# The same instructions in another order on every engine, x tiles loaded ahead of the gate weights

### Which function is being tuned?

```python
# layer 0 (t_emb = cond): 64 steps in time, 16 states x 512 channels
xr, gate = jnp.split(x @ W_in.T, 2, axis=-1)
xc = silu(causal_conv4(xr + t_emb) + b_conv)
xn = layernorm(xc) * ln_g + ln_b
Bm, Cm, dt = jnp.split(xn @ W_xproj.T, 3, axis=-1)
Ad = 1.0 + tanh(dt @ W_dt.T + b_dt) * 0.01 * -tanh(A_log)
Bd = Bm * minimum(norm(xn), 1.0)
h = clip(h * Ad_t + Bd_t * xn_t, -10, 10); y_t = C_t . h     # for each t
x = x + ((y + D * xn) * silu(gate)) @ W_out.T
# layer 1 (styles s1, s2 = halves of cond): 16 heads of 16
z = layernorm(x * s1)
q, k = z @ Wq.T * q_dc, z @ Wk.T * k_dc
v = z @ Wv.T * v_dc * s2
out = softmax(q k^T * scale) v
x = x + out @ Ww.T * w_dc + v @ Wu.T * u_dc
```

### Which lines change?

The calls are the same, but for keep_busy: its products go from 24, 10, 2, 10, 1 to 24, 5, 4, 1, 2. The lists of all five engines are reordered and the bank table follows. The diff, cut to its core:

```diff
-            load_x(0, 1, "ld_x0"); load_win(); load_cols(); load_x(1, 2, "ld_x1"); load_wx(); load_gate()
-            load_rows(); load_x(2, TPC, "ld_x2"); load_d(); load_l1(); load_out(); load_x(TPC, NT, "ld_x3")
+            load_x(0, 1, "ld_x0"); load_win(); load_cols(); load_x(1, 2, "ld_x1"); load_wx(); load_rows()
+            load_x(2, TPC, "ld_x2"); load_gate(); load_d(); load_l1(); load_x(TPC, NT, "ld_x3"); load_out()
...
 TensorE, the first calls
-            keep_busy(0, 24); project_in(0); project_in(1); fold_dt(); project_gate(0); project_gate(1); fold_norm()
-            transpose_xc(0); project_in(2); project_bc(0); project_gate(2); project_in(3); transpose_xc(1)
-            project_bc(1); project_gate(3); turn_bc(0); keep_busy(1, 10); project_in(4); weights(0); project_in(5)
-            spread(0, 0); project_in(6); project_bc(2); turn_bc(1); transpose_xc(2); spread(0, 1); project_in(7)
+            keep_busy(0, 24); project_in(0); project_in(1); fold_dt(); keep_busy(1, 5); fold_norm(); project_in(2)
+            transpose_xc(0); project_in(3); project_bc(0); project_gate(0); project_bc(1); transpose_xc(1)
+            project_gate(1); project_gate(2); keep_busy(2, 4); turn_bc(0); transpose_xc(2); project_in(4)
+            project_in(5); weights(0); project_in(6); spread(0, 0); turn_bc(1); project_bc(2); sum_squares()
...
 TensorE, in the tail
-            project_v(7); project_w(3); keep_busy(2, 2); scores(4); keep_busy(3, 10); scores(5); transpose_p(4, 1)
-            transpose_p(4, 0); transpose_v(4); project_u(7); weigh_v(4); transpose_p(5, 1); transpose_p(5, 0)
+            project_v(7); project_u(6); scores(4); project_u(7); transpose_v(4); scores(5); transpose_p(4, 1)
+            transpose_p(4, 0); transpose_v(5); transpose_v(6); weigh_v(4); scores(6); transpose_o(4)
...
 ScalarE, around the decay of tile 0
-            take_tap(2, 1); normalise(1); take_tap(2, 2); take_bc3(0); take_tap(3, 1); decay(0)
-            squares_of_weights(); turn_x(act, 4); bounds(0); take_weights(0); square_sum(1); take_tap(3, 3)
+            take_tap(3, 0); decay(0); square_sum(1); bounds(0); take_tap(3, 1); normalise(2); take_tap(4, 3)
+            take_weights(0); squares_of_weights(); take_bc3(1); take_tap(4, 1); silu(3); decay(1); take_tap(4, 2)
...
 GpSimd, the first calls
-            memory(); constants(); turn_x(pool, 0); turn_x(pool, 1); turn_x(pool, 2); turn_x(pool, 3)
-            add_taps(pool, 1, 1); root_front(0); add_taps(pool, 1, 0); convolve(pool, 1); skip(pool, 0); norm(0)
-            root_front(1); widen_bc(0); add_taps(pool, 2, 0); gain(pool, 1); shift(pool, 1); scale_rows(0); lay_b(0)
+            memory(); constants(); turn_x(pool, 0); turn_x(pool, 1); add_taps(pool, 1, 1); add_taps(pool, 1, 0)
+            root_front(0); convolve(pool, 1); turn_x(pool, 2); add_taps(pool, 2, 1); add_taps(pool, 2, 0)
+            root_front(1); norm(0); convolve(pool, 2); widen_bc(0); gain(pool, 1); shift(pool, 1); root_front(2)
...
 VectorE, tile 1 of the recurrence
-            scan(0, 7); take_bc(2); decays(1); scan(0, 8); scan(0, 9); scan(0, 10); scan(0, 11); stats_front(3)
-            add_style(7); scan(0, 12); scan(0, 13); scan(0, 14); scan(0, 15); bias_front(3); scale_b(2); scan(1, 0)
-            scan(1, 1); scan(1, 2); scan(1, 3); add_skip(0); take_bc(3); scan(1, 4); scan(1, 5); scan(1, 6)
-            scan(1, 7); decays(2); stats_front(4); scan(1, 8); scan(1, 9); scan(1, 10); bias_front(4); scan(1, 11)
-            demodulate(); scan(1, 12); residual(0); scan(1, 13); scan(1, 14); scale_b(3); scan(1, 15)
+            scan(0, 10); scan(0, 11); scan(0, 12); scan(0, 13); scan(0, 14); scale_b(2); scan(0, 15); stats_front(4)
+            take_bc(3); scan(1, 0); bias_front(4); scan(1, 1); add_skip(0); scan(1, 2); decays(2); scan(1, 3)
+            scan(1, 4); scan(1, 5); scan(1, 6); scan(1, 7); scan(1, 8); scan(1, 9); scan(1, 10); scan(1, 11)
+            scan(1, 12); scan(1, 13); scan(1, 14); scale_b(3); scan(1, 15); stats_front(5); take_bc(4); scan(2, 0)
```

More of the change, by code:

```diff
@@ L57 @@
     'dt': (7,),
[L58 to L70, removed]
[3 rows of a table removed]
-    'skip': (2, 1, 3, 3, 2, 2, 1, 2),
[7 rows of a table removed]
-    'fin': (2, 1, 1, 1, 0, 0, 1, 3),
-    'fill': (0, 0, 0, 1, 0),
+    'fold': (7,),
+    'dsum': (3,),
+    'dsumt': (2,),
+    'in': (7, 6, 6, 3, 3, 2, 3, 3),
+    'proj': (7, 5, 2, 0, 1, 0, 0, 1),
+    'xcT': (5, 7, 5, 2, 2, 2, 2, 2),
+    'bc3': (6, 3, 0, 1, 1, 0, 1, 3),
+    'wa': (6, 1, 3, 3, 3, 3, 3, 1),
+    'gate': (6, 4, 6, 3, 1, 1, 1, 3),
+    'read': (3, 3, 3, 3, 3, 2, 0, 0),
+    'ygT': (1, 1, 0, 0, 3, 1, 3, 2),
+    'out': (1, 1, 0, 0, 0, 1, 3, 3),
+    'xmT': (3, 2, 1, 0, 1, 3, 1, 0),
[3 rows of a table added]
+    'skip': (3, 1, 1, 3, 1, 1, 2, 2),
[7 rows of a table added]
+    'fin': (2, 2, 2, 3, 2, 1, 3, 0),
+    'fill': (0, 0, 0, 1, 1),
 }
@@ L655, in _ @@
[L655 to L679, removed]
@@ new lines, in _ @@
+            transpose_xc(3); spread(0, 1); project_in(7); weights(1); project_bc(3); read_out(0, 0); spread(0, 2)
+            read_out(0, 1); project_bc(4); spread(0, 3); read_out(0, 2); transpose_xc(4); spread(1, 0); turn_bc(2)
+            read_out(0, 3); project_bc(5); project_gate(3); spread(1, 1); weights(2); read_out(1, 0); spread(1, 2)
+            read_out(1, 1); spread(1, 3); read_out(1, 2); transpose_xc(5); spread(2, 0); turn_bc(3); read_out(1, 3)
+            project_gate(4); weights(3); spread(2, 1); read_out(2, 0); project_gate(5); spread(2, 2); read_out(2, 1)
@@ new lines, in _ @@
+            transpose_yg(0); project_out(0); spread(2, 3); transpose_yg(1); read_out(2, 2); project_out(1)
+            transpose_xc(6); spread(3, 0); turn_bc(4); project_bc(6); project_bc(7); read_out(2, 3); spread(3, 1)
+            weights(4); read_out(3, 0); spread(3, 2); read_out(3, 1); spread(3, 3); read_out(3, 2); transpose_xc(7)
+            spread(4, 0); transpose_yg(2); read_out(3, 3); project_out(2); transpose_xm(0); turn_bc(5); spread(4, 1)
+            transpose_yg(3); project_out(3); transpose_z(0); spread(4, 2); project_v(0); weights(5); project_qk(0)
@@ new lines, in _ @@
+            spread(4, 3); read_out(4, 0); read_out(4, 1); read_out(4, 2); turn_sums(); spread(5, 0); turn_bc(6)
+            read_out(4, 3); transpose_xm(1); project_gate(6); project_gate(7); spread(5, 1); transpose_z(1)
+            read_out(5, 0); weights(6); project_qk(1); project_v(1); transpose_xm(2); transpose_yg(4); spread(5, 2)
+            read_out(5, 1); transpose_z(2); project_out(4); project_v(2); spread(5, 3); read_out(5, 2)
+            project_qk(2); transpose_xm(3); project_u(0); project_u(1); spread(6, 0); turn_bc(7); read_out(5, 3)
@@ new lines, in _ @@
+            transpose_z(3); project_u(2); project_qk(3); transpose_yg(5); spread(6, 1); project_out(5); scores(0)
+            weights(7); read_out(6, 0); transpose_xm(4); project_v(3); transpose_p(0, 0); spread(6, 2)
+            transpose_p(0, 1); transpose_v(0); read_out(6, 1); transpose_z(4); transpose_xm(5); project_v(4)
+            weigh_v(0); spread(6, 3); transpose_o(0); project_qk(4); transpose_z(5); read_out(6, 2); project_v(5)
+            spread(7, 0); project_qk(5); read_out(6, 3); scores(1); transpose_v(1); transpose_v(2); spread(7, 1)
@@ new lines, in _ @@
+            read_out(7, 0); transpose_yg(6); transpose_p(1, 0); transpose_p(1, 1); project_out(6); weigh_v(1)
+            spread(7, 2); transpose_xm(6); transpose_o(1); project_w(0); read_out(7, 1); project_w(1); scores(2)
+            spread(7, 3); transpose_z(6); read_out(7, 2); project_qk(6); transpose_p(2, 1); transpose_p(2, 0)
+            project_u(3); project_u(4); read_out(7, 3); project_u(5); scores(3); transpose_yg(7); weigh_v(2)
+            project_out(7); transpose_p(3, 1); transpose_p(3, 0); transpose_xm(7); transpose_v(3); transpose_o(2)
@@ L688, in _ @@
+            transpose_p(7, 1); transpose_o(6); keep_busy(3, 1); weigh_v(7); project_w(6); transpose_o(7)
+            keep_busy(4, 2); project_w(7)
         @block.scalar
@@ L874, in _ @@
[L874 to L883, removed]
@@ L884, in _ @@
-            decay(5); take_ygT(3); bounds(5); take_weights(5); square_sum(6); normalise(7); normalise_style(3)
-            take_bc3(6); decay(6); take_qk(2); take_ygT(4); bounds(6); take_zT(3); take_qk(3); take_weights(6)
-            exp(0, 0); exp(0, 1); take_pT(0, 0); block_values(0); take_pT(0, 1); block_values(1); take_ygT(5)
-            square_sum(7); take_oT(0); normalise_style(4); take_bc3(7); take_zT(4); decay(7); bounds(7); take_qk(4)
-            block_values(2); normalise_style(5); take_zT(5); take_weights(7); take_qk(5); take_ygT(6); exp(1, 1)
@@ new lines, in _ @@
+            take_tap(3, 0); decay(0); square_sum(1); bounds(0); take_tap(3, 1); normalise(2); take_tap(4, 3)
+            take_weights(0); squares_of_weights(); take_bc3(1); take_tap(4, 1); silu(3); decay(1); take_tap(4, 2)
```

(77 more changed lines are left out.)

67 lines of the change are left out of this document (19 added, 48 removed), and 20 rows, old and new, of the table BANKS.

### What did one profiled run look like?

One profiled execution on the slowest core, in us unless ns is written; L12 is line 12 of the kernel. 1 busy time (PEld: TensorE's weight loads), 2 busy tenths in 40 slices (PEclk: granted clock), 3 DMA queues, 4 the chain that ended last, 5 costly groups with the idle time before them and its releaser, 6 DMA issues. The chain is left out here.

```text
span 278.0 us, 5723 instructions; the slowest of 8 cores (272.1 to 278.0 us)
## 1 busy us (share of the span) xinstructions
PE 241.0 (87%) x1932; PEld 150.3 (54%) x1935; DVE 196.7 (71%) x358; ACT 128.6 (46%) x335; POOL 126.7 (46%) x167
## 2 busy tenths in 40 slices
PE   8979998886878988988798779989997999898883
PEld 3847776443234355444464427556654667766563
DVE  1464428888799867887886776798769787567553
ACT  2492799789693333114210303373413422317670
POOL 4107589588848425354153641875023006145111
PEclk9996999999779999999999979999999999999999
DMA  5999000000000000000000000000000001010011
GB/s 138 130 117 308 22 1 4 0 0 4 0 1 2 0 0 2 0 1 4 0 0 2 1 2 1 0 2 0 4 0 0 2 2 38 4 40 0 6 35 40
DMA packets 8396, 6.36 MB, mean 23 GB/s; under 512 B 5024, under 2 KB 7200, under 8 KB 8240
## 3 DMA queue, kind: packets, MB, share of 16 engines
q1 hardware_dynamic: 8368, 6.00, 9.7%
HBM read 4.95 MB, written 1.05 MB: 22 GB/s over the span
## 5 line engine op out<-in xcount | busy, mean ns | idle before, releaser
L1155 DVE CUSTOM_DVE_ANT_0 g<-ps_u,g,hi 128x512 f32<-128x512 f32 x126 | 101.9, 809 | 29.8 <-PE ps_u L505 15.5
L505 PE MATMUL ps_u<-xn,Wb 32*128 32x512 f32 x256 | 38.6, 670 | 15.7 <-DVE g L1155 15.5
L747 ACT ACTIVATE taps<-xr,cols 128x128 f32<-128x128 f32 x88 | 27.7, 395 | 4.5 <-DVE xr L1061 4.1
L513 PE MATMUL ps<-g,cms 128*32 128x512 f32 x192 | 27.3, 641 | 0.2
L505 PEld LDWEIGHTS ps_u<-xn,Wb 32*128 32x128 f32 x256 | 11.0, 188 | 26.0 <-issue 25.5
L305 POOL TENSOR_TENSOR yg<-yd,sg 128x512 f32<-128x512 f32 x7 | 8.9, 1270 | 20.7 <-issue 16.1
L853 ACT ACTIVATE room<-room 128x512 f32<-128x512 f32 x16 | 10.0, 630 | 17.8 <-DVE room L1189 17.6
L341 POOL TENSOR_TENSOR room<-room,x_all 128x256 f32<-128x256 f32 x7 | 6.8, 972 | 21.0 <-DVE room L1217 20.9
L324 POOL TENSOR_TENSOR room<-qk_all,head_scale 128x512 f32<-128x512 f32 x12 | 12.4, 1058 | 7.8 <-ACT qk_all L836 4.2
L334 POOL TENSOR_TENSOR x_all<-x_all,fu 128x256 f32<-128x256 f32 x8 | 5.8, 727 | 17.8 <-DVE fu L1208 17.8
L298 POOL TENSOR_TENSOR dx<-xn,rows 128x512 f32<-128x512 f32 x8 | 10.1, 1267 | 7.4 <-DVE yd L1163 5.8
(11 more groups left out here) (229 smaller groups left out, 525.9 us busy)
## 6 DMA issues: line engine op xcount, KB each, us to landing
L1T<-L1T_dram SPq DMA_DIRECT2D x1, 1280.0 KB, 15.1
WinT<-WinT_dram SPq DMA_DIRECT2D x2, 512.0 KB, 6.0
out_dram<-room SPq DMA_DIRECT2D x8, 128.0 KB, 2.2
WoutT<-WoutT_dram SPq DMA_DIRECT2D x1, 512.0 KB, 14.6
x_all<-xT_dram SPq DMA_DIRECT2D x2, 256.0 KB, 11.7
x_all<-xT_dram SPq DMA_DIRECT2D x4, 64.0 KB, 3.0
rows<-ln_g_dram SPq DMA_DIRECT2D x1, 256.0 KB, 9.5
rows<-ln_b_dram SPq DMA_DIRECT2D x1, 256.0 KB, 13.1
```

Source lines behind the costliest of these rows:

```text
L505: pe.matmul(ps_u[r][:, :], Wb[32 * r:32 * r + 32, n % 2, i, :], xn[32 * r:32 * r + 32, n % 2, :], start=True, stop=True).then_inc(s["u"], 1)
L513: mm = pe.matmul(ps[32 * r:32 * r + 32, :], cms[:, n % 2, r, 32 * i:32 * i + 32], g[:, UB * i + r, :], start=(i == 0), stop=(i == BURSTS - 1))
L747: ins = act.activation(by_time(dst), split_time(xr[:, m, t0:t0 + T, :].rearrange("p t s -> p (t s)")), ACT.Identity, bias=col["conv_b"][:, ...
L1155: dve._custom_dve(bass.dve_ops.TENSOR_ADD_SAT, out=g[:, t % RING, :], in0=ps_u[t % UB][:, :], in1=before, s0=hi[:, at], s1=lo[:, at]).then ...
```

### What were the times without the change?

| | before |
|---|---|
| time, median of 3 runs | 277.47 us (277.37 to 277.81) |
| the profiled execution: its own time | 280.34 us |
| its span, slowest core (core 4) | 278.0 us |
| spans of the 8 cores | 272.1 to 278.0 us |
| TensorE busy | 241.0 us (87%) |
| VectorE busy | 196.7 us (71%), of it 101.9 us in the step L1155 |
| ScalarE, GpSimd busy | 128.6 us, 126.7 us |

### Did it help?

The kernel now needs 7.1% more time.

| | before | after |
|---|---|---|
| time, median | 277.64 us (4 runs) | 297.86 us (297.06 to 298.45, 4 runs) |
| ratio to before | | 1.0705 (95%: 1.0638 to 1.0772) |
| profiled: span of the slowest core | 278.0 us | 295.8 us |
| spans of the 8 cores | 272.1 to 278.0 us | 290.4 to 295.8 us |
| mean granted TensorE clock, by core | 0.960 to 0.986 | 0.913 to 0.935 |

What follows compares the result with a forecast made beforehand. The prediction saw a chain of three stages: head, VectorE's 128 dependent steps, attention tail. Its terms summed as 277.5 - 1.5 (head) + 0.5 (burst ends) - 1.3 (tail) = 275.2 us, range 270.5 to 280.5 us.

Steps and rivals of the forecast that it cites:

- No instruction of the recurrence becomes shorter, so only waits can go.: Opening step, on VectorE's 128 dependent steps from 43.9 to about 229 us: the change can only remove waits; no size given.
- The head, a gain of 1.5 us: Before the recurrence: x tiles no longer wait behind gate weights and the weights' squares move away; estimated gain 1.5 us.
- the wait of 2.02 us: Before the recurrence: TensorE waited 2.02 us for x tiles standing behind the gate half of the weights.
- GpSimd's turn of x behind gate 0: Before the recurrence: GpSimd's second turn of x waits for gate 0, so bc_wide, at 33.00 us, comes barely earlier.
- Empty burst ends, a loss of 0.5 us with 7.7 at most: In the recurrence: ten burst ends without other VectorE work; 7.7 us lost at most, counted as 0.5 us.
- The 0.94 us for each: In the recurrence: VectorE's idle time at each of 17 burst ends where TensorE was late, against 0.17 us between steps.
- TensorE gets lighter bursts there: At the bare burst ends, mostly in tiles 1 to 3: one reason to count 0.5 us lost, not 7.7 us.
- The count of ten empty ends: In the recurrence: the new order has 10 bare burst ends, each making VectorE wait about a microsecond for TensorE.
- The tail, a gain of 1.3 us: Attention tail: last skip product moves into a gap in place of filler, value transposes come earlier; 1.3 us gained.
- The strongest way to the other side: In the recurrence: bare burst ends cost 0.77 us each in full, giving 282.4 us; chance of slower 0.29.

### Why was the prediction wrong?

The forecast was 275.2 us, a gain of 2.3 us, with 270.5 to 280.5 us as the range; measured was 297.86 us, a loss of 20.2 us.

**The main cause of the outcome.** The new order leaves TensorE idle in tiles 0 and 1 of the recurrence, it falls to half clock there, and all that stands between two bursts then takes twice its time. Shown: zero-valued products in the idle stretches, with nothing else moved, brought the granted clock from 0.92 to 0.99 and the time from 297.9 to 287.9 us, 10.0 of the 20.2 us. Most of the other 10 us is there at full clock too: on the three cores of the filled kernel whose clock was 1.00 all through, the first step came about 3 us later than in the kernel before, the recurrence took about 6 us more (190.3 against 184.5), and the tail 1.1 us less. The rest fell on cores that still had some half clock (the slowest of them spanned 287.4 us, these three 281.7 to 281.9).

In the recurrence the second cause is that nine places between two bursts of four steps no longer have other VectorE work in them. At these nine the steps waited 5.7 us in all before the change, 14.6 us in the filled kernel at full clock and 19.7 us in the changed kernel. Emptying ten such places in the kernel before, by its VectorE list alone, made it 17 us slower (296.2 us), though that edit also released TensorE later. It isn't the only one: VectorE's other calls waited longer too, 10.8 us against 5.9 on a full-clock core, mostly for GpSimd and TensorE, and no run separates the two.

**"No instruction of the recurrence becomes shorter, so only waits can go."** The opening step failed by what it left out: instructions can become longer. A spread of four steps took 1.14 us at full clock and 2.09 at half, the gate product 1.95 and 3.75. The clock had no term in the sum. The trace of before already showed 0.66 between 20 and 30 us on core 4, after TensorE had waited for 2.02 us, and two slices of 0.7 in the recurrence, which was the sign to price it.

**The head, a gain of 1.5 us.** Wrong in sign: the first step came 4.2 us later on the median core. The x tiles do come earlier (on core 3, at full clock in both kernels, the product that needs them starts at 16.5 us against 19.2), but the wait of 2.02 us that the step was built on was that of one slow core; on another core of the same execution it was 0.35 us. The prediction named the counterweight, GpSimd's turn of x behind gate 0, and then called its effect "barely earlier": bc_wide, a piece of GpSimd's that the first step needs, came 2.0 us later (30.80 against 28.82 us, core 3), though that core's first input product began 0.6 us earlier. On top of that the gate products, moved away, left a gap of 1.04 us in TensorE's work; four of eight cores fell to half clock there and took their first step at 44.9 us or later, and with the gap filled all eight had taken it by 43.2 us.

**Empty burst ends, a loss of 0.5 us with 7.7 at most.** Mis-sized, and the decisive step. The 0.94 us for each was an average over ends that had VectorE work in them, so that part of TensorE's answer was already hidden; an empty end shows the whole answer: 1.48 us at full clock (at six of the nine empty ends of the filled kernel), 2.43 to 2.65 at half. The excess over the 0.17 us between steps is 1.31 us, or 11.8 us for nine ends, before the clock; as some of the nine had been waited at before, the traces show 8.9 us more there at full clock and 14.0 us more in the changed kernel. And "TensorE gets lighter bursts there" was counted as a relief, where it was the load that had kept the clock up: from 60 to 68 us it was busy for 2.6 us of 8, and 0.50 was granted from 68 us on.

**The count of ten empty ends** was off by one; there are nine.

**The tail, a gain of 1.3 us.** Right in sign and nearly in size: from the last step to the end 48.6 us against 49.7. Which of the moved products gave it was not run apart.

**The strongest way to the other side**, empty ends that cost their wait in full, gave 282.4 us. It was part of the right mechanism and too small by 15.5 us, as it had neither the 1.48 us of an empty end, nor the later head, nor the clock.

### What carries over to other kernels?

An engine that answers in turns with another costs its whole answer wherever its partner has nothing else to do: keep the partner's independent calls at the hand-overs, not between its own steps, and price an empty hand-over by the full chain (here 1.48 us), not by the average wait of filled ones. Work on TensorE that seems movable also carries its clock: before taking work out of a stretch, look at how busy the stretch stays, and price the half clock as a term of its own. A call moved off a hand-over still needs its inputs where it now stands: add up the waits of such calls too. And read a head from several cores; the slowest core of one execution can be the odd one.

### What did the runs show of the hardware that was not expected?

- A short gap can be enough: in the head of the changed kernel one core was idle for 0.25 us and 1.04 us between 9 and 16 us, and had a clock of 0.56 from 16 to 20 us; another core of the same execution, with the same gap of 1.04 us, stayed at 1.00. Four of the eight cores fell there; with the gap filled by five more products none did, and all eight started within 1.1 us of each other. The Trainium skill, "TensorE: Matmul & The Clock Gate", Part 1, section "What's actually happening", says that the clock depends on how busy the engine has been recently; that busier stretches hold it agrees with the 0.99 of the filled kernel.
- Filler is no free remedy. It gave 10 us where it stood in front of waits (69 products, clock 0.92 to 0.99), and nothing where it had to be put ahead of spreads that weren't late before (79 products: the clock went from 0.95 to 0.96, the time from 296.2 to 298.8 us).
- The same kernel in the same execution can meet its heavy stretch at either clock, from core to core. With the sums of the squares put back where TensorE had been idle, two of the eight cores had 0.97 and 0.99 from 66 to 90 us and needed 194 to 196 us for the recurrence, the median core 200.4 us; the slowest core sets the kernel's time, so it gained nothing.
